# The last stage's first batch spread over its units, its rows loaded first, and the features' low halves ahead of the choices

## The chip, the cores and the metric

One core of a Trainium2 chip runs the whole program in one launch. The metric is the device time of one execution in microseconds, as the median of several runs. TensorE (PE) multiplies, VectorE (DVE), ScalarE (ACT) and GpSimd (POOL) do the rest, and SyncE (SP) issues the transfers. Each engine runs its own instructions in order and waits for the others through semaphores.

## The reference

Two transformer layers with modulated norms work on 8 batches of 512 tokens with 256 features, all in float32: causal attention, a mixture of experts, gated linear attention (GLA) with its own feed-forward, and at last a feed-forward whose hidden values are made sparse. Of each four hidden values only the two with the largest magnitude are kept:

```python
def _sparsify_2to4(h):
    g = h.reshape(B, S, I // 4, 4)
    _, idx = jax.lax.top_k(jnp.abs(g), 2)
    mask = (pos == idx[..., 0:1]) | (pos == idx[..., 1:2])
    return (g * mask.astype(g.dtype)).reshape(B, S, I)
...
h = _layernorm(x, axis=-1) * (1 + cb) + sb
hidden = silu(h @ w_gate) * (h @ w_up)
x = x + gb * (_sparsify_2to4(hidden) @ w_down)
```

Here `w_gate` and `w_up` are 256 x 1024 and `w_down` is 1024 x 256; `cb`, `sb` and `gb` are the scale, shift and gate of the batch.

## The kernel before

**Split numbers.** Every product is made from high and low halves: a float32 value is rounded to a high half by a copy on ScalarE, and the low half is the value less that copy, a subtraction on VectorE (`low`, L71) or on GpSimd. `products` (L61) then issues three matmuls, L64 to L66, for high by high, high by low and low by high.

**Stages.** Four stages run one after the other, each in a block of its own that ends with a barrier and a clearing of semaphores. The third, `gla_stage` (L1473), handles batch after batch in two lanes. In its last step only the feed-forward of batch 7 is left (`back` is set and `now` is not), in six units c = 0 to 5: `gate_up` and `down` on TensorE, `activate` (SiLU, L2020) and `act_high` (L2028) on ScalarE, `hidden` (L2235) on VectorE, `act_low` (L1710) on GpSimd. `down(c)` needs `act_low(c)`; `gate_up(c)` needs `hidden(c - 1)`. At the end stand `sum_up` (L2240) and `last_sum` (L2245, L2246) on VectorE and the store of the rows.

**SpfFront** (L2354), called `following` in that stage, does beside this step what the last stage needs for its batch 0: the norm (`normalise` on VectorE, `norm` on ScalarE), eight transposes on TensorE, the modulation (`modulate`, ScalarE, four passes, of which two give the whole value and two the high half), the low half of the features, and both halves of the gate and up weights of the first five of eight units (`weights_high`, `weights_low`). On which unit c each part hangs is written out by hand in the three loops at L1884, L2048 and L2271.

**The last stage**, `sparse_ffn_stage` (L2438), has for each batch two sets of four units, a unit being 128 of the 1024 hidden values for all 512 tokens. TensorE runs `gate_up` of unit u, 12 matmuls of 512 columns, and then `down` of unit u - 9, 12 matmuls of 256 columns. `gate_up` of unit u needs the `hidden` product of unit u - 2 (VectorE, L2688), since only two units of `gu` lie in PSUM. ScalarE makes the SiLU (`activate`, L2608) and the magnitude (L2612) of each unit. When a set of four is complete, VectorE compares the magnitudes (`flag_neighbours` L2695, `flag_others` L2699 and L2700), counts (`count_wins`, L2705 to L2709), and keeps (`choose`, L2719, four of them); then ScalarE makes the high half of what is kept (`high_of`, L2618) and VectorE the low half (`low_of`, L71).

**The features of the next batch** are made in the same loops: `moments` (L2663 to L2668) and `root` (L2673 to L2678, ten small operations) on VectorE, `norm` (L2625) on ScalarE, `transpose_x` on TensorE after unit 4, `modulate` (L2601, L2602) on ScalarE after unit 5, `hT_low` (L71, out `hTl`) on VectorE in unit 6. `gate_up` of the next batch's unit 0 waits for it. VectorE runs its pieces strictly in the order that the loop at L2738 writes out:

```python
                    if (s, e) == (1, 2):
                        for r in range(rivals):
                            choose(n - 1, r)
                        if b + 1 < B:
                            hT_low(b + 1)
```

In batch 0 some extra work comes in. SyncE loads, in this order, the late gate and up weights of units 5 to 7 (L2520), the down weights (L2521), the rows of batch 1 (L2506), the residual rows and the gate row. ScalarE makes the high halves of the late weights after unit 0 and all eight of the down weights after unit 1 (L2593), GpSimd the low halves behind it (L2539). The raw late weights lie in `kept[0]` and the raw down weights in `kept[1]`, so `choose` must not write there before the halves are made. VectorE has moments(1), root(1) and moments(2) between the products of units 0 and 1.

## Time and profile before

| What | Value |
|---|---|
| Time, median of 3 runs | 2592.56 us (2590.37 to 2593.53) |
| The profiled execution, its own time | 2590.72 us |
| Its span from first to last instruction | 2589.1 us |
| Mean granted TensorE clock | 0.973 |
| TensorE busy | 2426.2 us (94%) |
| VectorE busy | 1911.9 us (74%) |
| ScalarE busy | 1283.3 us (50%) |
| Last stage, first matmul to the end | 2275.71 to 2589.1 us |

The profile is one execution. Times count from the first instruction. A matmul shown with 0.39 us is pipelined: at the full clock (2.4 GHz) such matmuls start 0.23 us apart, at the half clock (1.2 GHz) they show 0.63 us and start 0.43 apart. The list of waits says for whom an engine was idle; the order of time gives each instruction with its start, its length, and in brackets the idle time ahead of it and what ended it.

### The profile page before, as it was taken

To read this page: it belongs to the slowest core of one execution; us is meant where nothing else is said; L and a number is where in the kernel's file an instruction comes from. 1 tells how busy PE (TensorE), PEld (TensorE's weight loads), DVE (VectorE), ACT (ScalarE), POOL (GpSimd) and SP (SyncE) were. 2 spreads that over 40 slices of the span, in tenths; PEclk is the share of its full clock that TensorE was granted. 3 is DMA by queue.
4 is the path that set the end of the run, shared out by engine and by line. 5 is a ranking of instruction groups with operands and counts; after the bars stand their busy time and mean duration, and the time that the engine had idled before them with its cause. 6 is when DMAs were issued, how large, how long until landed. Compare 5 with 4: busy or idle time off the path is not lost. (4 is left out here: it accounts for less than half of the span.)

```text
span 2589.1 us, 44853 instructions
## 1 busy us (share of the span) xinstructions
PE 2426.2 (94%) x15688; PEld 2115.8 (82%) x15688; DVE 1911.9 (74%) x4704; ACT 1283.3 (50%) x2867; POOL 340.0 (13%) x331
## 2 busy tenths in 40 slices
PE   4999999999999999999999999987999999779997
PEld 2999999999999999999998788874776777658887
DVE  4777777777777777777777777876777776469997
ACT  1555555555555555555555333324555455335552
POOL 4710000000000000000220232331222232110000
PEclk7999999999999999999999999996999999889999
DMA  4411112112121121121210111022011000121111
GB/s 137 148 61 58 67 49 76 49 49 80 52 76 49 41 84 49 49 76 49 100 69 21 36 54 50 29 62 70 29 38 40 31 32 19 48 71 35 54 37 45
DMA packets 83545, 146.83 MB, mean 57 GB/s; under 512 B 6448, under 2 KB 60096, under 8 KB 83280
## 3 DMA queue, kind: packets, MB, share of 16 engines
q1 hardware_dynamic: 79888, 133.49, 14.7%
q0 software_dynamic: 3520, 11.54, 1.4%
q8 instruction: 83, 1.36, 0.2%
q14 instruction: 54, 0.44, 0.1%
HBM read 61.02 MB, written 16.88 MB: 30 GB/s over the span
## 5 line engine op out<-in xcount | busy, mean ns | idle before, releaser
L653 ACT ACTIVATE att_probs<-att_probs,att_neg_top 128x128 f32<-128x128 f32 (+3 forms) x512 | 283.4, 555 | 264.6 <-DVE att_neg_top L742 261.5
L742 DVE CUSTOM_DVE_ANT_0 att_probs<-att_work,keep_causal 128x128 f32<-128x128 f32 (+3 forms) x512 | 227.5, 488 | 73.0 <-PE att_work L66 62.2
L71 DVE TENSOR_TENSOR att_probs_tl<-att_work,att_probs_th 128x384 fp32r<-128x384 f32 (+1 forms) x384 | 206.0, 591 | 4.4 <-ACT att_probs_th L665 4.4
L64 PE MATMUL att_proj<-moef_first_hTh,att_staged 128*128 128x512 f32 x512 | 200.7, 392 | 5.7 <-DVE moef_first_hTl L71 3.9
L65 PE MATMUL att_proj<-moef_first_hTl,att_staged 128*128 128x512 f32 x512 | 201.8, 394 | 0.0
L66 PE MATMUL att_proj<-moef_first_hTh,att_staged 128*128 128x512 f32 x512 | 201.7, 394 | 0.0
L633 ACT ACTIVATE att_qkTh<-att_proj 128x512 fp32r<-128x512 f32 x256 | 148.8, 587 | 86.3 <-PE att_proj L66 86.2
L665 ACT ACTIVATE att_probs_th<-att_work 128x384 fp32r<-128x384 f32 (+1 forms) x384 | 174.1, 533 | 23.8 <-PE att_work L537 23.8
L71 DVE TENSOR_TENSOR att_qkTl<-att_proj,att_qkTh 128x512 fp32r<-128x512 f32 x256 | 165.0, 683 | 17.6 <-ACT att_qkTh L633 17.6
L537 PE MATMUL att_work<-keep_ident,att_probs 128*128 128x128 f32 x1280 | 164.0, 275 | 10.2 <-DVE att_probs L750 10.2
L750 DVE TENSOR_SCALAR att_probs<-att_probs,att_inv_total 128x128 f32<-128x128 f32 (+3 forms) x512 | 169.1, 394 | 4.5
L64 PE MATMUL att_work<-att_qkTh 128*128 128x128 f32 (+3 forms) x512 | 165.1, 322 | 3.4 <-DVE att_probs_tl L71 2.0
L65 PE MATMUL att_work<-att_qkTl,att_qkTh 128*128 128x128 f32 (+3 forms) x512 | 165.8, 324 | 0.0
L66 PE MATMUL att_z_ps<-att_probs_th,att_vl 128*128 128x512 f32 (+3 forms) x512 | 165.4, 323 | 0.0
L66 PE MATMUL att_work<-att_qkTh,att_qkTl 128*128 128x128 f32 (+3 forms) x512 | 164.9, 322 | 0.0
L65 PE MATMUL att_z_ps<-att_probs_tl,att_vh 128*128 128x512 f32 (+3 forms) x512 | 164.5, 321 | 0.0
L472 POOL CAST moef_arena<-att_raw 128x512 fp32r<-128x512 f32 x12 | 7.4, 620 | 1172.3 <-DMA att_staged<-moef_arena 1172.3
L64 PE MATMUL att_z_ps<-att_probs_th,att_vh 128*128 128x512 f32 (+3 forms) x512 | 158.4, 309 | 0.0
L559 PE MATMUL att_o_ps<-att_w_oh,att_zTh 128*128 (+1 forms) x512 | 150.2, 293 | 1.4 <-DVE att_zTl L71 1.4
L71 DVE TENSOR_TENSOR att_zTl<-att_z_ps,att_zTh 128x512 fp32r<-128x512 f32 x128 | 88.2, 689 | 83.6 <-ACT att_zTh L642 83.6
L64 PE MATMUL att_proj<-att_w_vh,moef_first_hTh 128*128 (+1 forms) x512 | 149.7, 292 | 0.0
L537 PEld LDWEIGHTS att_work<-keep_ident,att_probs 128*128 128x128 f32 x1280 | 138.3, 140 | 12.8 <-DVE att_probs L750 12.6
(536 smaller groups left out, 7196.5 us busy)
## 6 DMA issues: line engine op xcount, KB each, us to landing
att_staged<-moef_arena SPq DMA_DIRECT2D x128, 512.0 KB, 2.9
att_x_in<-in_x_dram SPq DMA_DIRECT2D x8, 512.0 KB, 5.5
att_raw<-in_wqk_dram POOLq DMA_DIRECT2D x16, 256.0 KB, 3.3
att_x_res<-in_x_dram SPq DMA_DIRECT2D x8, 512.0 KB, 5.0
x<-att_raw SPq DMA_DIRECT2D x8, 512.0 KB, 3.3
moe_residual<-x SPq DMA_DIRECT2D x8, 512.0 KB, 4.6
x<-moey_rows SPq DMA_DIRECT2D x8, 512.0 KB, 3.2
spf_residual<-x SPq DMA_DIRECT2D x8, 512.0 KB, 4.6
```

The costliest lines, as they stand in the source:

```text
L64: nc.tensor.matmul(out, still[0], moving[0], start=start, stop=False, **kw)
L65: nc.tensor.matmul(out, still[0], moving[1], start=False, stop=False, **kw)
L66: return nc.tensor.matmul(out, still[1], moving[0], start=False, stop=stop, **kw)
L71: return nc.vector.tensor_tensor(out, whole, high.bitcast(F32), ALU.subtract)
L472: nc.gpsimd.tensor_copy(high, raw[:, n]).then_inc(front.high, 1)
L537: mm = nc.tensor.transpose(work[:, bank, c:c + P], probs[:, off[i] + j * P:off[i] + (j + 1) * P], ident[:])
L559: mm = nc.tensor.matmul(o_ps[:, t, :], zT[a][i][:, at], w_o[j][:, bass.ds(h, 1), :].rearrange("p o n -> p (o n)"), start=(first and t % 2 ...
L633: nc.scalar.activation(qkT[0][:, w], proj[:, w], ACT.Copy).then_inc(qk_high.sem, 1)
L653: nc.scalar.activation(row, row, ACT.Exp, bias=neg_top[:, i:i + 1], scale=-1.0, accum_out=total[:, i:i + 1]).then_inc(exp_done.sem, 1)
L665: nc.scalar.activation(probs_t[0][:, lo:hi], work[:, bank, 0:hi - lo], ACT.Copy).then_inc(pt_high.sem, 1)
L742: nc.vector.tensor_tensor_reduce(out=probs[:, off[i]:off[i + 1]], in0=work[:, bank, col:col + n], in1=keep["causal"][:, S - n:S], scale=-s ...
L750: ins = nc.vector.tensor_scalar(row, row, inv_total[:, i:i + 1], None, ALU.mult)
```

## The change

Three things are done.

In the third stage's last step, the transposes follow unit 2 and not unit 3; the modulation is made in two calls, one after unit 2 and one after unit 3, and not in one after unit 4; the high halves of the weights come after units 4 and 5 and not 2, 3 and 4; on VectorE the low half of the features comes ahead of the last product and all five low halves of the weights behind it.

In batch 0 of the last stage, the rows of batch 1 are loaded first; the high halves of the eight down weights are made after units 1, 2 and 4, three, three and two at a time; VectorE has moments(1) after product 1, the root after product 2 and moments(2) after product 3; the norm comes ahead of the magnitude of unit 3; the transposes follow unit 5. The first choice waits for the three late weights' low halves only.

In every batch, VectorE makes the low half of the next batch's features ahead of the four choices of unit 6, not behind them.

```diff
--- before.py
+++ after.py
@@ -1889,7 +1889,7 @@
                         down(*back, c - 2)
                     if back:
                         gate_up(*back, c)
-                    if c == 3 and not now:
+                    if c == 2 and not now:
                         following.transpose(pe)
 
             first = (lanes[0], 0)
@@ -2052,9 +2052,9 @@
                     if not now:
                         if c == 1:
                             following.norm(act)
-                        if c == 4:
-                            following.modulate(act)
-                        following.weights_high(act, ((), (), (0, 1), (2, 3), (4,), ())[c])
+                        if c in (2, 3):
+                            following.modulate(act, c - 2)
+                        following.weights_high(act, ((), (), (), (), (0, 1), (2, 3, 4))[c])
                     if now and c == 1:
                         silu_of_gates(*now)
                     if coming and c == 3:
@@ -2291,14 +2291,12 @@
                     masked(*now, 1)
                 if back:
                     hidden(*back, 3)
-                if not now:
-                    following.weights_low(dve, (0, 1))
                 if now:
                     states(*now, 1, chunks - 1)
                 if back:
                     hidden(*back, 4)
                 if not now:
-                    following.weights_low(dve, (2, 3))
+                    following.low_of_features(dve)
                 if coming:
                     first_root(*coming)
                     root_norm(coming[0], coming[0].hn, coming[0].pre, rms1_root, coming[0].hn_done)
@@ -2311,8 +2309,7 @@
                 if back and not now:
                     hidden(*back, 5)
                 if not now:
-                    following.low_of_features(dve)
-                    following.weights_low(dve, (4,))
+                    following.weights_low(dve, range(following.units))
                 if back and (coming or not now):
                     sum_up(*back)
                 if now:
@@ -2412,16 +2409,14 @@
         pe.wait_ge(self.normed, 1)
         transpose_rows(self.nc, self.ps, self.x, self.keep["ident"]).then_inc(self.in_psum, 1)
 
-    def modulate(self, act):
+    def modulate(self, act, k):
         act.wait_ge(self.in_psum, 1)
-        for k in range(KD):
-            scale, shift = (self.keep["mod"][:, 1, n * KD + k, 0:1] for n in (CB, SB))
-            self.nc.scalar.activation(self.whole[:, k, :], self.ps[:, k, :], ACT.Identity, bias=shift, scale=scale)
-            ins = self.nc.scalar.activation(self.hT[0][:, k, :], self.ps[:, k, :], ACT.Identity, bias=shift, scale=scale)
-        ins.then_inc(self.hT_whole, 1)
+        scale, shift = (self.keep["mod"][:, 1, n * KD + k, 0:1] for n in (CB, SB))
+        self.nc.scalar.activation(self.whole[:, k, :], self.ps[:, k, :], ACT.Identity, bias=shift, scale=scale)
+        self.nc.scalar.activation(self.hT[0][:, k, :], self.ps[:, k, :], ACT.Identity, bias=shift, scale=scale).then_inc(self.hT_whole, 1)
 
     def low_of_features(self, dve):
-        dve.wait_ge(self.hT_whole, 1)
+        dve.wait_ge(self.hT_whole, KD)
         low(self.nc, self.hT[1][:], self.whole, self.hT[0][:]).then_inc(self.hT_ready, 1)
 
     def weights_high(self, act, units):
@@ -2517,9 +2512,9 @@
 
             for s, count in ((x_loaded[0], 16), (rooted, 1), (normed, 1), (in_psum, 1), (hT_whole, 1), (hT_ready, 1)):
                 sp.sem_inc(s, count)
+            load(1)
             sp.dma_start(kept[0][:, 0:late, :], io["sp_in"][:, front.units:, :]).then_inc(w_loaded, 16)
             sp.dma_start(raw_down, io["sp_down"]).then_inc(down_loaded, 16)
-            load(1)
             load_residual(0)
             sp.wait_ge(keep["x3_stored"].sem, keep["x3_stored"].done(B // 2 - 1))
             for b in range(B + 3):
@@ -2579,16 +2574,21 @@
             for u in range(B * units + lag):
                 if u < B * units:
                     gate_up(u // rivals, u % rivals)
-                    if u % units == rivals and u + rivals < B * units:
+                    if u % units == rivals + (u < units) and u + rivals < B * units:
                         transpose_x(u // units + 1)
                 if u >= lag:
                     down((u - lag) // rivals, (u - lag) % rivals)
 
         @block.scalar
         def _(act):
+            raw_pieces = {(0, 0): (0, late), (0, 1): (late, late + 3), (0, 2): (late + 3, late + 6), (1, 0): (late + 6, late + 8)}
+
             def weights_high(lo, hi):
-                act.wait_ge(*((w_loaded, 16) if lo < late else (down_loaded, 16)))
                 for n in range(lo, hi):
+                    if n == 0:
+                        act.wait_ge(w_loaded, 16)
+                    if n == late:
+                        act.wait_ge(down_loaded, 16)
                     dst, _, src = split_pieces(n)
                     nc.scalar.activation(dst, src, ACT.Copy).then_inc(w_high, 1)
 
@@ -2635,12 +2635,12 @@
                     if (s, e) == (1, 3):
                         for r in range(rivals):
                             high_of(n - 1, r)
+                    if (n, e) == (0, 3):
+                        norm(1)
                     magnitude(n, e)
-                    if n == 0 and e == 0:
-                        weights_high(0, late)
-                    if n == 0 and e == 1:
-                        weights_high(late, late + units)
-                    if (s, e) == (0, 2) and b + 1 < B:
+                    if b == 0:
+                        weights_high(*raw_pieces.get((s, e), (0, 0)))
+                    if (s, e) == (0, 2) and 0 < b < B - 1:
                         norm(b + 1)
                     if (s, e) == (1, 1) and b + 1 < B:
                         modulate(b + 1)
@@ -2715,7 +2715,7 @@
                 s = n % sets
                 op, bound = ((ALU.is_ge, 2.0), (ALU.is_ge, 1.0), (ALU.is_le, 0.0), (ALU.is_le, 1.0))[e]
                 if n < sets and e == 0:
-                    dve.wait_ge(w_low, late + units)
+                    dve.wait_ge(w_low, late + n * units)
                 ins = nc.vector.scalar_tensor_tensor(kept[s][:, e, :], score[:, e, :], bound, hid[s][:, e, :], op, ALU.mult)
                 ins.then_inc(kept_done, 1)
 
@@ -2739,11 +2739,14 @@
                 b, s = n // sets, n % sets
                 for e in range(rivals):
                     hidden(n, e)
+                    if (n, e) == (0, 1):
+                        moments(1)
+                    if (n, e) == (0, 2):
+                        root(1, 1)
+                    if (n, e) == (0, 3):
+                        moments(2)
                     if (s, e) == (0, 0):
-                        if b == 0:
-                            moments(1)
-                            root(1, 1)
-                        if b + 2 < B:
+                        if b > 0 and b + 2 < B:
                             moments(b + 2)
                         if n >= 1:
                             flag_neighbours(n - 1)
@@ -2770,10 +2773,10 @@
                         flag_others(n - 1)
                         count_wins(n - 1)
                     if (s, e) == (1, 2):
+                        if b + 1 < B:
+                            hT_low(b + 1)
                         for r in range(rivals):
                             choose(n - 1, r)
-                        if b + 1 < B:
-                            hT_low(b + 1)
                     if (s, e) == (1, 3):
                         for r in range(rivals):
                             low_of(n - 1, r)
```

## Rows read from the trace of the kernel before

**Rows 1.** Waits of TensorE in the last stage: us in total, times, longest.
```profile
PE spf_gu L64 <- DVE spf_hTl L71: 7.0, 4, 4.6
```

**Rows 2.** Windows, batches 0 and 1: length; PE, PEld, DVE, ACT, POOL busy; clock; DMA.
```profile
2275.70:2314.30 38.60, 28.23 (x105) 22.28 (x105) 21.12 (x49) 19.24 (x38) 9.35 (x11) 0.85 0.33 112
2314.30:2349.40 35.10, 34.82 (x189) 30.07 (x189) 31.71 (x60) 17.42 (x31) 0.00 (x0) 0.95 0.05 16
```

**Rows 3.** Order of time on TensorE at the holes: start, length, line, idle before.
```profile
2283.65 0.39 PE L64 MATMUL spf_gu<-spff_hTh,glaf_weightsh 128*128 128x512 f32 x1
...
2292.33 0.79 PE L64 MATMUL spf_gu<-spff_hTh,spff_acth 128*128 128x512 f32 x1 [5.72 <-DVE spf_hid L2688]
...
2314.28 0.50 PE L64 MATMUL spf_gu<-spf_hTh,glaf_weightsh 128*128 128x512 f32 x1 [4.63 <-DVE spf_hTl L71]
...
2384.86 0.50 PE L64 MATMUL spf_gu<-spf_hTh,glaf_weightsh 128*128 128x512 f32 x1 [0.79 <-DVE spf_hTl L71]
```

**Rows 4.** Order of time on VectorE in batch 0.
```profile
2284.34 1.41 DVE L2663 BATCH_NORM_STATS2 spf_stats<-spf_x 128x6 f32<-128x256 f32 x4 [1.96 <-DMA spf_x<-x]
...
2286.20 1.24 DVE L2668 TENSOR_SCALAR spf_var_eps<-spf_mv 128x4 f32<-128x4 f32 x1
...
2291.58 0.69 DVE L2688 TENSOR_TENSOR spf_hid<-spf_silu,spf_gu 128x512 f32<-128x512 f32 x1
...
2304.87 0.69 DVE L2688 TENSOR_TENSOR spf_hid<-spf_silu,spf_gu 128x512 f32<-128x512 f32 x1 [0.92 <-ACT spf_silu L2608]
...
2310.59 2.49 DVE L2719 SCALAR_TENSOR_TENSOR spf_kept<-spf_score,spf_hid 128x512 f32<-128x512 bf16 x4
2313.00 1.22 DVE L71 TENSOR_TENSOR spf_hTl<-spf_xn,spf_hTh 128x1024 fp32r<-128x1024 f32 x1
```

**Rows 5.** Order of time on ScalarE in batch 0.
```profile
2282.41 0.63 ACT L2612 ACTIVATE spf_mag<-spf_hid 128x512 f32<-128x512 f32 x1 [0.76 <-DVE spf_hid L2688]
2282.95 1.66 ACT L2593 ACTIVATE spf_w_lateh<-spf_kept 128x512 fp32r<-128x512 f32 x3
2284.51 0.57 ACT L2608 ACTIVATE spf_silu<-spf_gu 128x512 f32<-128x512 f32 x1
...
2292.84 2.54 ACT L2593 ACTIVATE spf_w_downh<-spf_kept 128x256 fp32r<-128x256 f32 x8
...
2297.16 2.06 ACT L2625 ACTIVATE spf_xn<-spf_x,spf_shift,spf_rstd 128x256 f32<-128x256 f32 x4
```

**Rows 6.** DMA issues at the stage's start: size of one, us to landing.
```profile
spf_kept<-in_sp_down_dram SPq DMA_DIRECT2D x1, 1024.0 KB, 6.7
...
spf_kept<-in_sp_in_dram SPq DMA_DIRECT2D x1, 768.0 KB, 4.6
```

**Rows 7.** Order of time at the third stage's end, all engines, not in sequence.
```profile
2260.88 0.40 PE L66 MATMUL gla_X<-gla_hTh,gla_weightsl 128*128 128x512 f32 x1
...
2267.19 0.58 PE L1871 MATMUL gla_Y<-gla_weightsh,gla_acth 128*128 128x256 f32 x1 [3.56 <-POOL gla_actl L1710]
...
2263.45 0.59 ACT L2020 ACTIVATE gla_t<-gla_X 64x512 f32<-64x512 f32 x1
...
2265.50 1.64 POOL L1710 TENSOR_TENSOR gla_actl<-glaf_last_y,gla_acth 128x512 fp32r<-128x512 f32 x1 [3.60 <-ACT gla_acth L2028]
2265.93 1.76 DVE L71 TENSOR_TENSOR spff_actl<-glal_rows,spff_acth 128x512 fp32r<-128x512 f32 x1
2270.16 1.23 DVE L2240 TENSOR_TENSOR glaf_last_y<-gla_Y,gla_h 128x1024 f32<-128x1024 f32 x1 [2.48 <-PE gla_Y L1871]
```

**Rows 8.** Order of time in batch 2: a VectorE product, the modulation's last pass.
```profile
2361.53 0.69 DVE L2688 TENSOR_TENSOR spf_hid<-spf_silu,spf_gu 128x512 f32<-128x512 f32 x1 [2.28 <-ACT spf_silu L2608]
...
2378.70 0.78 ACT L2602 ACTIVATE spf_hTh<-spf_out,keep_mod 128x512 fp32r<-128x512 f32 x1
```

**Rows 9.** Order of time on TensorE, an earlier idle of 2 us.
```profile
1771.12 0.50 PE L64 MATMUL gla_X<-glaf_weightsh,spff_hTh 128*128 128x512 f32 x1 [2.01 <-ACT glal_area L1986]
...
1772.62 0.63 PE L66 MATMUL gla_X<-glaf_weightsh,spff_hTl 128*128 128x512 f32 x1
```

## The prediction

> **What bounds the kernel now.** The change touches only the hand-over from the third stage (the gated linear attention with its feed-forward) to the last one (the sparse feed-forward), and the last stage itself, so I read only the time after 2230 us. Batches are counted from 0. First the list of whom TensorE waits for in the last stage [rows 1]: the largest is the low half of the features, before the odd batches (7.0 us, 4.6 of it before batch 1). The windows by batch [rows 2] then say where it is slack: in batch 0 TensorE is busy 28.2 of 38.6 us, in batch 1 nearly throughout but at a mean clock of 0.95, the mark of a restart at the half clock. Later batches are full at TensorE except for a wait at the start (0.79 us before batch 3) [rows 3]. So TensorE bounds the stage where it is fed; the first batch is bound by something else. The order of time on TensorE [rows 3] shows its two holes there: 5.72 us before unit 3, and 4.63 before batch 1. The rows of VectorE and ScalarE [rows 4, 5] say what fills them.
>
> **Hole one, the first batch.** VectorE has the moments of batches 1 and 2 and a root queued between the products of units 0 and 1. It waits for the rows until 2284.3 and reaches the second product only at 2291.58 [rows 4], though the SiLU for it ended at 2285.1 [rows 5]. After the change product 1 comes directly after product 0, so it ends at about 2285.8, before TensorE ends unit 2 (2292.33 - 5.72 = 2286.6) [rows 3]. The wait is gone, and so is the half clock behind it: unit 3 starts at 0.79 us a matmul where unit 2 was at 0.39, and that unit lost about 2.4 us.
>
> I walk the new order on the old clock (the stage's first matmul stays at 2275.7). A unit takes 2.8 us at full clock (unit 2 from 2283.65 to 2286.6, whose matmuls start 0.23 apart) [rows 3]. TensorE alone would end units 3 to 7 and the eight transposes (0.9) at 2301.5. The other arm goes through VectorE and ScalarE. The two moments and the root took 2291.58 - 2284.34 = 7.24 us, of which 1.1 is one small operation that took 1.24 instead of 0.17 beside GpSimd, so a moment costs 2.05 and the root 2.0 [rows 4]. Moments(1): 2285.8 to 2288.4 with half of such a block. Product 2: 2289.0. Root(1): 2291.0. ScalarE meanwhile: magnitudes 0.6 each, three halves of the down weights at a time for 0.95 (eight took 2.54), SiLU 0.55; so SiLU 3 ends at 2291.0, product 3 at 2291.7. The norm (2.06) now stands ahead of magnitude 3 and ends at 2293.1; magnitude 3 and SiLU 4 follow, product 4 ends at 2295.0 and product 5 at 2297.5. Modulation (four, some 0.67 apart, the last of such a four in [rows 8]) runs to 2300.9, SiLU 6 to 2301.5. VectorE spends 4.5 us on flags and counts behind product 5 (from 2304.87 plus a product of 0.6 to 2309.99, where another product stands, and then the choices at 2310.59) [rows 4], so product 6 ends at 2302.6. Now the low half of the features (1.15) comes ahead of the four choices (2.4): 2303.8. Batch 1 starts there and not at 2314.3: 10.5 us less. Blocks by GpSimd, whose down-weight pieces now fall beside the root's ten small operations, can take back 1.3; I take 9.8 (range 9.2 to 10.5).
>
> **What is moved past queues.** The rows' load now stands ahead of two weight loads on SyncE. The 768 KB of late weights landed 4.6 us after issue and the 1024 KB 6.7 [rows 6]; with 512 KB more in front (the three together took until 2284.3 [rows 4], some 1.5 us for 512 KB) the late weights land near 2281.8. ScalarE wants them at 2282.95 [rows 5], so nothing waits; SiLU 1, and behind it product 1 and unit 3, stand behind that wait, so each us beyond 2283.8 would cost one. The down weights must be there by 2286.4 and come by 2284.3. Rows first by itself is worth nothing here: VectorE reaches them only at 2285.8, and even in third place they had landed.
>
> **The hand-over.** TensorE ended unit 5 of the third stage's last feed-forward at 2260.88 + 0.40, but ScalarE came to its SiLU only at 2263.45, behind four modulations and a weight piece [rows 7]. These are now spread over earlier units; in front of that SiLU stand two weight pieces (0.55 each), which begin where the modulation began. The SiLU starts at about 2261.3, 2.15 us sooner, and with it product 5, GpSimd's low half and the last down product (2267.19, then 2265.05). That product ran at half clock after 3.56 us idle; after 1.7 us it may stay at full clock, and then takes 1.45 instead of 2.9. VectorE, though, now has five weight halves (0.62 each) between product 5 and the sum that waits for the down product. They run from 2262.6 to 2265.7, or to 2266.9 with one block of 1.1 like that of the row of 1.76 us [rows 7]. The sum, which started at 2270.16, starts at 2266.9 (down at full clock) or 2268.1 (half clock). Gain 3.2 or 2.1; zero at worst, if GpSimd is held until VectorE is through all five (2265.7 + 1.6 + 2.9 at the half clock). I take 3.2 because the idle that remains is half the one that cost the clock. The transposes move from unit 3 to unit 2 of the same feed-forward and move 0.8 us of TensorE with them; they cost the same there.
>
> The rows show the port: GpSimd took 1.64 us over the low half that began inside a VectorE operation, and VectorE 1.76 over one that began inside GpSimd's [rows 7], against 0.69 for a product of as many elements [rows 4]. The Trainium skill, "SBUF — State Buffer", section "SBUF: two separate sides", calls this an exclusive lock, held for the whole instruction by whichever of GpSimd and a VectorE operation with two SBUF inputs starts first. It speaks against putting five such operations beside GpSimd's last piece. By that rule GpSimd waits for at most the rest of one of them and VectorE for one whole GpSimd operation, the 2266.9 above; without it the sum would have been ready for at 2265.7 and the down product would decide, 3.6 us gained.
>
> **Batch 1 and the steady ones.** Batch 1 took 35.1 us [rows 2]; at a mean clock of 0.95, which is 1.75 us of it; with the small wait at its end gone too, at full clock it takes some 33.2. The new idle ahead of it is 2.3 us. After 2.01 us idle elsewhere the clock fell about a us after the restart (matmuls of 0.63) [rows 9], so I let it fall here too and count only 0.4; if it does not, 1.9. Before batches 3 to 7 the wait of 0.79 and the slow first matmul (0.50 for 0.39) vanish [rows 3]: 0.9 each, 4.5 in five. What takes the place of this wait: the low half ends 2.4 us sooner, TensorE is ready 0.8 sooner, so TensorE is the bound and VectorE has 1.6 us in hand; it had 2.28 of idle before one product of every batch [rows 8]. The choices end 1.15 later, exactly where the low half ended, and the next product stands where it stood. The high halves on ScalarE follow them by 0.6 and end as VectorE comes to need the first. The wait for modulation now stands ahead of the choices. Modulation ended at 2379.5 (2378.70 + 0.78), and the place where the low half will stand opened at 2381.2: 1.7 us to spare [rows 8].
>
> **Sum.** 9.8 + 3.2 + 0.4 + 4.5 = 17.9, call it 18. The profiled execution took 2590.7 us, 1.6 around its span of 2589.1; the median of the runs is 1.8 above it. So 2572.7 against the profiled one, 2574.5 against the median of 2592.56.
>
> **Rivals.** (1) *The tight loop moves to VectorE or the choices.* If the choices' 1.15 us reach the kept halves that the down products wait for, or VectorE's 1.6 in hand is not there, the 4.5 go and at most 1.15 a batch comes back: gain 18 - 4.5 - 0 to 3, time 2579.5 to 2582. For it: VectorE is nearly full in batch 1 (31.7 of 35.1 us) [rows 2]. Against: 2.28 idle in the others. 0.08. (2) *The late weights or rows land late* (the loads overlap, so an order of issue need not be one of arrival): if the 768 KB come with the last of the three at 2284.3, 0.5 to 1.4 lost, at 2288, 5 lost: 2575 to 2580. 0.06. (3) *The hand-over gives nothing*, GpSimd being held: 2577.7; 0.08. (4) *Rows first does nothing*: the change doesn't do what its first words say, yet the time is the same, as said; inside the forecast. (5) *Slower.* The low half's wait for modulation now blocks the choices, products and kept halves behind it. It decides once modulation ends more than 1.7 + 1.6 us later than now against VectorE. Then every one of six batches is longer by the rest, and to eat the other 13.5 us too, modulation must be late by 3.3 + 13.5/6 = 5.5 us, which would give 2594 and more from there on. Modulation is 2.7 us altogether and follows product 5, as before: 0.02. The forecast itself: 0.76.
>
> The range: best case 3.6 + 10.5 + 1.9 + 4.5 = 20.5 with a us of spread between runs, 2571 down to 2570.5; worst case of the bounds 1 + 9.2 + 0.3 + 3.5 = 14, and rival 1: 2578.6 to 2580.5. A measurement here can tell about 0.2%, 5.2 us. Faster by more than that 0.95, within 0.03, slower 0.02.
>
> **What would show it.** Right: no wait for a product before unit 3 of the first batch; about 2.3 us before batch 1; no wait for the features' low half before batches 2 to 7, a period of 34.6 where it was 35.5 (2349.4, the end of batch 1 in [rows 2], to 2384.86 in [rows 3]); the stage's first matmul 3 us sooner, the last SiLU of the third stage near 2261.3. Wrong: a DMA as releaser of a ScalarE weight half or of the moments; TensorE waiting for kept halves within a batch; the last down product of the third stage after 2266; VectorE waiting for modulation in front of the low half.

## The result and the profile after

| | Before | After |
|---|---|---|
| Median | 2591.58 us, 4 runs (2590.37 to 2593.53) | 2573.36 us, 4 runs (2571.66 to 2578.28) |
| The profiled execution, its own time | 2590.72 us | 2578.28 us |
| Its span | 2589.1 us | 2576.7 us |

The ratio is 0.9936, with a 95% interval of 0.9923 to 0.9948: faster by 18.2 us, or 0.6%. The median lies 1.1 us under the forecast of 2574.5 and inside its range. The profiled execution, however, is the slowest of its four runs and gained only 12.4 us against its counterpart. A landmark in the order of time on SyncE's queue explains that: the store of batch 6's rows in the third stage, a place that the change does not touch. In the kernel before:

```profile
2228.66 0.37 SPq L1647 DMA_DIRECT2D x<-gla_t  x1
```

In the kernel after:

```profile
2234.60 0.37 SPq L1647 DMA_DIRECT2D x<-gla_t  x1
```

The profiled execution of the changed kernel came there 5.9 us late, in a part of the program that is the same. Over all profiles of this study that store was issued anywhere from 2228.3 to 2236.6. So I compare lengths from this landmark on; for the changed kernel's two profiles they agree within 0.3 us. The table is worked out from the order of time on SyncE and TensorE. "Hand-over" is from the landmark to the last stage's first matmul, a batch from its first matmul to that of the next one, "rest" from batch 7's first matmul to the end.

| Kernel | hand-over | batch 0 | batch 1 | batches 2 to 6, each | rest | last stage | landmark to end |
|---|---|---|---|---|---|---|---|
| before | 47.05 | 38.57 | 35.10 | 35.47 | 62.34 | 313.39 | 360.44 |
| after | 43.79 | 30.65 | 33.31 | 34.42 | 62.25 | 298.31 | 342.10 |
| after, a second profile | 43.78 | 30.40 | 33.33 | 34.42 | 62.35 | 298.18 | 341.96 |
| low half behind again | 42.81 | 32.10 | 35.92 | 35.47 | 62.52 | 307.92 | 350.73 |
| hand-over undone | 44.76 | 30.37 | 33.31 | 34.42 | 62.51 | 298.29 | 343.05 |
| batch 0 undone | 43.74 | 35.84 | 33.31 | 34.42 | 62.57 | 303.82 | 347.56 |
| rows third | 43.86 | 30.51 | 33.31 | 34.42 | 62.19 | 298.11 | 341.97 |
| GpSimd after the root | 43.79 | 28.47 | 34.66 | 34.42 | 62.47 | 297.70 | 341.49 |
| three mends | 44.68 | 26.73 | 34.66 | 34.42 | 62.49 | 295.98 | 340.66 |
| two mends | 43.76 | 27.42 | 34.65 | 34.42 | 62.24 | 296.41 | 340.17 |
| kept busy | 43.78 | 26.46 | 34.66 | 34.42 | 62.58 | 295.80 | 339.58 |

From the landmark to the end the changed kernel takes 18.3 us less, which is what the medians show: 3.3 in the hand-over, 7.9 in batch 0, 1.8 in batch 1, 1.05 in each of five batches. First the list of TensorE's waits from 2255 us on, kernel after (total, times, longest):

```profile
...
PE spf_gu L64 <- DVE spf_hTl L71: 3.1, 1, 3.1
PE gla_Y L1871 <- POOL gla_actl L1710: 2.2, 2, 1.6
PE spf_gu L64 <- DVE spf_hid L2688: 1.8, 1, 1.8
```

Against [rows 1], the wait for the low half is left before batch 1 alone, 3.1 instead of 4.6 us, and is gone before all later batches. The wait for a product inside batch 0 is down from the 5.72 us of [rows 3] to 1.8, at another unit. The windows of batches 0 and 1 (length; PE, PEld, DVE, ACT, POOL busy; clock; DMA), against [rows 2]:

```profile
2278.39:2309.04 30.65, 25.82 (x104) 20.49 (x104) 20.32 (x45) 17.07 (x34) 9.94 (x11) 0.91 0.40 140
2309.04:2342.35 33.31, 33.31 (x188) 28.91 (x189) 32.59 (x62) 18.74 (x33) 0.00 (x0) 1.00 0.05 17
```

Batch 1 now runs wholly at the full clock. The order of time on TensorE at the holes and at batch 3's start, against [rows 3]:

```profile
2296.66 0.47 PE L64 MATMUL spf_gu<-spff_hTh,spf_w_lateh 128*128 128x512 f32 x1 [1.77 <-DVE spf_hid L2688]
...
2309.04 0.50 PE L64 MATMUL spf_gu<-spf_hTh,glaf_weightsh 128*128 128x512 f32 x1 [3.07 <-DVE spf_hTl L71]
...
2376.66 0.28 PE L2569 MATMUL spf_out<-spf_w_downh,spf_kept1l 128*128 128x256 f32 x1
2376.77 0.39 PE L64 MATMUL spf_gu<-spf_hTh,glaf_weightsh 128*128 128x512 f32 x1
```

The 5.72 us before unit 3 are gone; 1.77 stand before unit 5. Batch 3 starts without a gap. VectorE in batch 0 (its order of time), against [rows 4]:

```profile
2287.97 0.69 DVE L2688 TENSOR_TENSOR spf_hid<-spf_silu,spf_gu 128x512 f32<-128x512 f32 x1 [2.74 <-ACT spf_silu L2608]
...
2291.05 0.69 DVE L2688 TENSOR_TENSOR spf_hid<-spf_silu,spf_gu 128x512 f32<-128x512 f32 x1
2291.65 0.75 DVE L2673 TENSOR_SCALAR spf_rstd<-spf_var_eps 128x4 int32<-128x4 int32 x1
...
2292.84 0.71 DVE L2677 SCALAR_TENSOR_TENSOR spf_rstd<-spf_root_tmp,spf_rstd 128x4 f32<-128x4 f32 x1
2293.58 0.67 DVE L2675 TENSOR_TENSOR spf_root_tmp<-spf_rstd 128x4 f32<-128x4 f32 x1
2294.28 0.66 DVE L2676 SCALAR_TENSOR_TENSOR spf_root_tmp<-spf_root_tmp,spf_var_eps 128x4 f32<-128x4 f32 x1
...
2295.83 0.68 DVE L2688 TENSOR_TENSOR spf_hid<-spf_silu,spf_gu 128x512 f32<-128x512 f32 x1
...
2302.23 1.64 DVE L2699 TENSOR_TENSOR spf_flags<-spf_mag 128x1024 bf16<-128x1024 f32 x1
...
2307.77 1.22 DVE L71 TENSOR_TENSOR spf_hTl<-spf_xn,spf_hTh 128x1024 fp32r<-128x1024 f32 x1
2308.91 2.49 DVE L2719 SCALAR_TENSOR_TENSOR spf_kept<-spf_score,spf_hid 128x512 f32<-128x512 bf16 x4
```

GpSimd beside it:

```profile
2290.24 2.14 POOL L2534 TENSOR_TENSOR spf_w_downl<-spf_kept,spf_w_downh 128x256 fp32r<-128x256 f32 x3
2292.79 2.13 POOL L2534 TENSOR_TENSOR spf_w_downl<-spf_kept,spf_w_downh 128x256 fp32r<-128x256 f32 x3 [0.41 <-ACT spf_w_downh L2593]
```

The second product comes straight from its SiLU, with no moments or root ahead of it, and the low half stands ahead of the choices, as the change says. The root took from 2291.65 to 2295.83, 4.2 us, where I had 2.0: four of its small operations last 0.66 to 0.75 instead of 0.16, while GpSimd makes its down-weight pieces. ScalarE's norm waits for it (order of time, against [rows 5]):

```profile
2295.95 2.08 ACT L2625 ACTIVATE spf_xn<-spf_x,spf_shift,spf_rstd 128x256 f32<-128x256 f32 x4 [2.14 <-DVE spf_shift L2678]
```

The DMA issues, against [rows 6] (size, us to landing):

```profile
spf_kept<-in_sp_down_dram SPq DMA_DIRECT2D x1, 1024.0 KB, 7.6
spf_kept<-in_sp_in_dram SPq DMA_DIRECT2D x1, 768.0 KB, 5.6
```

Both come a us later after their issue than before, and nothing waits for either. The end of the third stage, all engines, not in sequence, against [rows 7]:

```profile
2271.11 0.39 PE L1871 MATMUL gla_Y<-gla_weightsh,gla_acth 128*128 128x256 f32 x1 [1.60 <-POOL gla_actl L1710]
...
2267.29 0.59 ACT L2020 ACTIVATE gla_t<-gla_X 64x512 f32<-64x512 f32 x1
...
2269.35 1.71 POOL L1710 TENSOR_TENSOR gla_actl<-glaf_last_y,gla_acth 128x512 fp32r<-128x512 f32 x1 [1.53 <-ACT gla_acth L2028]
...
2268.63 2.97 DVE L71 TENSOR_TENSOR glaf_weightsl<-gla_t,glaf_weightsh 128x512 fp32r<-128x512 f32 x3
...
2272.83 1.22 DVE L2240 TENSOR_TENSOR glaf_last_y<-gla_Y,gla_h 128x1024 f32<-128x1024 f32 x1
```

The last SiLU starts 32.69 us after the landmark, where it was 34.79. The last down product runs at the full clock after 1.60 us idle, and the sum starts 38.23 after the landmark instead of 41.50. VectorE comes to it straight from its weight halves, without a wait.

### The profile page after: what moved, and what is told of

Its sections match the earlier page's. It is cut to its first block and busy times, and to the rows that moved or that the text cites. A ratio compares the mean times of both kernels' runs of the same rounds, so it can differ in the third digit from the quotient of the medians.

```text
span 2576.7 us, 44854 instructions
## 1 busy us (share of the span) xinstructions
PE 2426.7 (94%) x15688; PEld 2116.8 (82%) x15688; DVE 1913.0 (74%) x4704; ACT 1284.3 (50%) x2867; POOL 340.2 (13%) x331
```

## The experiments

My theory after this: 18.3 us are the sum of three parts that hardly touch one another; what batch 0 lacks of the forecast is GpSimd's hold on the root's operations; and batch 1 gained more because the clock did not fall. The rivals: the batches' gain is something other than the order of low half and choices; the root is slow for a reason of its own; rows first is what made batch 0 short; the gain hung on modulation being early by luck.

**Low half behind the choices again.** One part of the diff taken back:

```diff
                     if (s, e) == (1, 2):
-                        if b + 1 < B:
-                            hT_low(b + 1)
                         for r in range(rivals):
                             choose(n - 1, r)
+                        if b + 1 < B:
+                            hT_low(b + 1)
```

> The changed kernel with the low half of the features behind the four choices again, in every batch; all else as changed. If the order of these two pieces on VectorE is what took away the waits: TensorE waits 0.8 us again before batches 2 to 7, its first matmul there shows 0.50 us, six batches are longer by 0.9 each, and batch 1 starts 2.4 us later (a wait of 5.5 instead of 3.07), with a restart at the half clock that costs 1.5 more. The last stage, from its first matmul to the end, is 298.3 us in the changed kernel and would be 307 to 308 here. Rival (VectorE or the choices bound the batch, so the order is worth nothing): 298 to 300.

Median 2582.95 us in 10 runs, ratio 0.9968 (0.9956 to 0.9981). The waits of TensorE, from 2255 us on:

```profile
PE spf_gu L64 <- DVE spf_hTl L71: 7.8, 4, 5.5
...
PE spf_gu L64 <- DVE spff_hTl L71: 1.9, 3, 0.8
```

All the waits of before are back, and the last stage is 9.6 us longer than with the change: 1.45 in batch 0, 2.6 in batch 1, 1.05 in each of five, and 0.3 in the rest. After the 5.45 us before batch 1 the clock is again at the lower level (0.50 from 2303.48 to 2307), which is in the 2.6. In batch 0 the loss should be the choices' 2.4 us; the missing 1.0 is the clock at the stage's start, which had a mean of 0.83 over the first 9.58 us here and of 0.72 in the changed kernel. As windows, first this kernel's, then the changed one's:

```profile
2271.38:2280.96 9.58, 9.58 (x35) 7.66 (x36) 1.65 (x4) 3.52 (x7) 2.45 (x2) 0.83 0.96 335
```

```profile
2278.39:2287.97 9.58, 9.58 (x31) 7.61 (x32) 0.69 (x2) 3.27 (x6) 1.48 (x2) 0.72 0.94 340
```

At the same clock the exchange of the two blocks would be worth 10.6 us here, over half of the whole gain.

**The hand-over undone.** The third stage's parts of the diff taken back, the last stage as changed:

```diff
-                    if c == 2 and not now:
+                    if c == 3 and not now:
                         following.transpose(pe)
...
-                        if c in (2, 3):
-                            following.modulate(act, c - 2)
-                        following.weights_high(act, ((), (), (), (), (0, 1), (2, 3, 4))[c])
+                        if c == 4:
+                            for k in range(KD):
+                                following.modulate(act, k)
+                        following.weights_high(act, ((), (), (0, 1), (2, 3), (4,), ())[c])
...
-                    following.weights_low(dve, range(following.units))
+                    following.low_of_features(dve)
+                    following.weights_low(dve, (4,))
```

> The changed kernel with the part in the third stage undone: transposes after unit 3, modulation in one piece after unit 4, weight halves on units 2 to 4, as before the change. Theory (that SiLU of the last unit was late behind the modulation): from the store of batch 6's rows to the first matmul of the last stage 47.0 us as in the kernel before, against 43.8 in the changed one; last product of GpSimd starts 2.1 us later; the last stage itself stays at 298.3. Rival (TensorE's clock, not the order on ScalarE, made the difference): 1.5 us or less.

Median 2578.26 us in 4 runs, ratio 0.9944 (0.9923 to 0.9965). The last stage is unchanged (298.29 against 298.31), so the two parts are separate. The hand-over came out 2.2 us shorter than expected, 44.76 for 47.0, and TensorE's order of time says why:

```profile
2266.57 0.38 PE L1871 MATMUL gla_Y<-gla_weightsh,gla_acth 128*128 128x256 f32 x1 [3.59 <-POOL gla_actl L1710]
```

The wait is that of before, 3.56 in [rows 7], 3.59 here; there the product started at 0.58 us a matmul, here it runs at the full clock. That is 1.3 us. Another 1.0 comes from the half clock that follows the third stage's last attention part: in the 12 us from 2 us behind the landmark, the mean granted clock was 0.73 in this kernel, 0.62 before. The kernel with the low half behind had 0.73 there too, with the changed order, and its hand-over took 42.81 us against 43.79. The order of work alone is then worth 3.3 - 1.3 = 2.0 us, the 2.1 by which the last SiLU moved, and the clock the rest.

**Batch 0 undone.** Moments, root, norm, weight pieces and transposes of batch 0 where they were; rows first, low half first and the shorter wait of the first choice kept. The part on VectorE:

```diff
-                    if (n, e) == (0, 1):
-                        moments(1)
-                    if (n, e) == (0, 2):
-                        root(1, 1)
-                    if (n, e) == (0, 3):
-                        moments(2)
                     if (s, e) == (0, 0):
-                        if b > 0 and b + 2 < B:
+                        if b == 0:
+                            moments(1)
+                            root(1, 1)
+                        if b + 2 < B:
                             moments(b + 2)
...
```

> The changed kernel with batch 0 of the last stage as before (moments, root and moments between products 0 and 1, all eight down-weight halves after unit 1, transposes after unit 4, norm behind magnitude 2); the rows are still loaded first and the low half of the features still comes first. Theory (the queue ahead of product 1 made the hole, not the load): the wait for a product before unit 3 is back, 4.5 to 5.7 us with a half-clock restart behind it; first matmul to batch 1 in 35 to 37 us against 30.65 in the changed kernel. Rival (the rows' load was the cause, so loading them first is enough): 31 to 32 us.

Median 2580.28 us in 4 runs, ratio 0.9947 (0.9928 to 0.9965). The wait before unit 3 is back:

```profile
PE spf_gu L64 <- DVE spf_hid L2686: 5.3, 1, 5.3
```

Batch 0 takes 35.84 us, 5.2 more than with the change, and all else stays. From the kernel before to this one the last stage loses 313.39 - 303.82 = 9.6 us, which is the exchange without the spread batch 0; from this one to the changed kernel 5.5, which is the spread. With the spread in place the exchange was worth 9.6 to 10.6, above: the two hardly depend on each other. The moves within batch 0 were taken back together only, so what each of them is worth alone isn't shown.

**Rows third.** The load of batch 1's rows behind the two weight loads again:

```diff
-            load(1)
             sp.dma_start(kept[0][:, 0:late, :], io["sp_in"][:, front.units:, :]).then_inc(w_loaded, 16)
             sp.dma_start(raw_down, io["sp_down"]).then_inc(down_loaded, 16)
+            load(1)
```

> The changed kernel with the rows of batch 1 loaded third again, behind the two weight loads. Theory (VectorE reaches these rows 10.2 us after the stage's first matmul, when they have landed in either place): first matmul to batch 1 in 30.6 us as before, no DMA ahead of the moments. Rival (rows first is what opened batch 0): the moments wait for the DMA and the period is 32 us or more.

One run: 2572.66 us, batch 0 30.51 us where the changed kernel had 30.65 and 30.40. The moments started at once behind product 1, at 2282.93, with no wait. Rows first is worth nothing here.

**GpSimd after the root.** One wait more on GpSimd, so that its down-weight pieces begin behind the root:

```diff
             for n in range(late + units):
+                if n == late:
+                    pool.wait_ge(rooted, 2)
                 pool.wait_ge(w_high, n + 1)
```

> The changed kernel with one wait more: GpSimd starts the low halves of the down weights only when root(1) is done. Theory (each of four small operations of the root was held 0.5 to 0.6 us by a GpSimd piece, and the root took 4.2 us instead of 2.0): the root takes 2.0, product 3 comes 2.2 us sooner, the wait of 1.77 before unit 5 is gone, and batch 1 starts 1.5 to 2.2 us sooner, 28.5 to 29.2 us after the first matmul. Later operations of VectorE with two SBUF inputs (the flags) may be held instead, up to 0.6 each. Rival (ScalarE's order, with the norm ahead of magnitude 3, sets the time): 30.2 or more.

Median 2572.46 us in 4 runs, ratio 0.9912 (0.9892 to 0.9933). VectorE's order of time, the root's first and last operation, the product behind it, and the flags:

```profile
2286.97 0.16 DVE L2675 TENSOR_SCALAR spf_rstd<-spf_var_eps 128x4 int32<-128x4 int32 x1
...
2288.94 0.16 DVE L2680 SCALAR_TENSOR_TENSOR spf_shift<-spf_mv,spf_rstd 128x4 f32<-128x4 f32 x1
2289.15 0.69 DVE L2690 TENSOR_TENSOR spf_hid<-spf_silu,spf_gu 128x512 f32<-128x512 f32 x1
...
2292.93 2.09 DVE L2697 TENSOR_TENSOR spf_flags<-spf_mag 128x1536 bf16<-128x1536 f32 x1
...
2296.68 1.22 DVE L2702 TENSOR_TENSOR spf_flags<-spf_mag 128x512 bf16<-128x512 f32 x1
```

The root takes 2.2 us, each operation 0.16, and the wait before unit 5 is gone. That the root is slow by itself is excluded. The pieces now hold flags instead, 2.09 us for 1.75 and 1.22 for 0.68. Batch 0 drops to 28.47, 2.2 less, as expected. But the last stage gained only 0.6: batch 1 grew from 33.31 to 34.66. Its first unit on TensorE, the product that the second unit needs, and the second unit's first matmul, in order of time:

```profile
2303.43 0.63 PE L64 MATMUL spf_gu<-spf_hTh,glaf_weightsh 128*128 128x512 f32 x1
...
2304.74 0.68 DVE L2690 TENSOR_TENSOR spf_hid<-spf_silu,spf_gu 128x512 f32<-128x512 f32 x1
...
2306.92 0.39 PE L64 MATMUL spf_gu<-spf_hTh,glaf_weightsh 128*128 128x512 f32 x1
```

The last two in the changed kernel:

```profile
2311.32 0.68 DVE L2688 TENSOR_TENSOR spf_hid<-spf_silu,spf_gu 128x512 f32<-128x512 f32 x1
...
2312.05 0.50 PE L64 MATMUL spf_gu<-spf_hTh,glaf_weightsh 128*128 128x512 f32 x1
```

After 2.98 us idle the clock fell to the lower level 0.6 us into unit 0 (matmuls of 0.63 us), where after 3.07 in the changed kernel it had stayed. The second unit starts 4.45 us after the first (2306.92 - 2302.47), in the changed kernel 3.01. Its product had ended 1.5 us before, so no engine held it up but TensorE's own clock: the 1.35 us of batch 1 are the price of the half clock.

**The changed kernel again**, beside the next three:

> The changed kernel itself, once more, as the measure for the next one on the same chip and for what varies between two profiles of one kernel. Theory: the periods of the last stage repeat within 0.1 us (30.65, 33.31, then 34.42 five times); only what hangs on TensorE's clock after an idle of 1.5 to 6 us can differ, by 1 to 1.5 us a place. Median 2570 to 2576 us.

Median 2573.14 us in 6 runs, ratio 0.9932 (0.9917 to 0.9947). The last stage differs by 0.13 from the first profile, the wait before batch 1 is 3.06 us, and the clock stays full.

**Modulation late.** Four passes of ScalarE over the same data, into a tile that nobody reads, ahead of every modulation in the last stage:

```diff
                 act.wait_ge(in_psum, b + 1)
+                for k in range(2 * KD):
+                    nc.scalar.activation(spare[:, k, :], turned[(b + 1) % 2][:, k % 2, :], ACT.Identity, scale=2.0)
                 for k in range(KD):
```

> The changed kernel with four more passes on ScalarE ahead of each modulation, into a spare tile (2.7 us a batch), to price the slower rival of the prediction. By that rival's sum, modulation may end 1.7 + 1.6 = 3.3 us later before TensorE waits, so nothing happens: 34.42 a batch. Against it: SiLU 6 stands behind the modulation on ScalarE, and product 6 behind it and ahead of the low half; in the trace of the changed kernel that chain has 0.6 us in hand, and TensorE 1.6, so 2.7 more would cost 0.5 to 0.6 a batch in the five steady ones (34.9 to 35.1), about 0.8 in batch 1 and 1.7 in batch 0: 5 us in all.

One run: 2585.95 us. The last stage took 303.89, 5.6 more than with the change. The four passes were to be 2.7 us; they delay modulation by 1.9 (2409.62 to 2411.53 below). By rival 5's sum, 3.3 us of delay were to be had for nothing; here 1.9 already cost. ScalarE and VectorE in order of time ahead of batch 4, and TensorE's first matmul of that batch:

```profile
2409.62 2.04 ACT L2600 ACTIVATE spf_spare<-spf_out 128x512 f32<-128x512 f32 x4
2411.53 0.81 ACT L2604 ACTIVATE spf_xn<-spf_out,keep_mod 128x512 f32<-128x512 f32 x1
...
2414.18 0.65 ACT L2611 ACTIVATE spf_silu<-spf_gu 128x512 f32<-128x512 f32 x1
...
2414.91 0.69 DVE L2691 TENSOR_TENSOR spf_hid<-spf_silu,spf_gu 128x512 f32<-128x512 f32 x1 [1.48 <-issue]
...
2416.79 0.50 PE L64 MATMUL spf_gu<-spff_hTh,glaf_weightsh 128*128 128x512 f32 x1 [1.20 <-DVE spff_hTl L71]
```

Not the low half waits first, but the product ahead of it: its SiLU stands behind modulation on ScalarE and ends at 2414.83. (The view puts the product's idle time of 1.48 us down to "issue", to no engine.) In hand are the 1.6 us between the low half's end and TensorE's need and what the product itself can give, not 1.7 + 1.6. Batches 3 and 5 took 35.86 and 35.84 us, batches 2, 4 and 6 34.42, 34.54 and 34.52: in batch 3 VectorE came to the sums 1.5 us later after the batch's start than in batch 2 (2410.82 - 2380.93 against 2374.94 - 2346.51), which uses up the margin. The odd batches hold the root of two batches, 2.2 us of VectorE in batch 3 of the changed kernel (2386.65 to 2388.83), and the even ones from 2 on none; that this is the reason isn't shown. Batch 0 took 31.45 us and batch 1, behind an idle of 4.06 us and at the half clock, 34.65. So the total is near the 5 us expected, but not batch by batch, and with a smaller delay than it was worked out from: that is luck.

**Three mends.** The wait of GpSimd, the scores of batch 0 moved behind the low half, and two of the weight halves at the hand-over ahead of the last product of the third stage:

```diff
...
                 if not now:
                     following.low_of_features(dve)
+                    following.weights_low(dve, (0, 1))
...
-                    following.weights_low(dve, range(following.units))
+                    following.weights_low(dve, range(2, following.units))
...
                             hT_low(b + 1)
+                        if b == 0:
+                            scores(0)
                         for r in range(rivals):
                             choose(n - 1, r)
```

> The changed kernel with three mends that the traces point to: GpSimd starts the down weights' low halves only behind root(1); in batch 0 the two score operations (1.3 us) come behind the low half of the features; in the third stage two of the five weight low halves move into the 1.24 us in which VectorE is idle ahead of the last product. Theory: first matmul to batch 1 in 27.4 to 27.8 us (28.47 with the first mend alone, 30.65 without), and batch 1 in 33.3 us if the clock stays full, 34.7 if it falls as it did with the first mend alone; store of batch 6's rows to the last stage's first matmul 43.3 to 43.7 instead of 43.8. In all 2 to 3.5 us faster than the changed kernel. Rival (the restart at half clock takes back what an earlier start of batch 1 gives): within 1.5 us of the changed kernel.

Median 2576.78 us in 6 runs, ratio 0.9932 (0.9915 to 0.9949). The last stage went down to 295.98 (0.7 us of its batch 0, against the next kernel, is a clock of 0.80 for 0.73 over the first 9.58 us), but the hand-over, expected at 43.3 to 43.7, grew by 0.9 to 44.68. VectorE and TensorE there (order of time):

```profile
2262.07 2.22 DVE L71 TENSOR_TENSOR glaf_weightsl<-gla_t,glaf_weightsh 128x512 fp32r<-128x512 f32 x2
...
2267.07 0.38 PE L1871 MATMUL gla_Y<-gla_weightsh,gla_acth 128*128 128x256 f32 x1 [2.23 <-POOL gla_actl L1710]
```

The two halves take 2.22 us instead of 1.2, held by GpSimd's piece of 2261.59, and the product behind them starts only at 2264.31; the place that I chose as a mend lies beside GpSimd too. This mend is a loss.

**Two mends**, the same without it:

> The changed kernel with the first two of the three mends: GpSimd's down-weight halves behind root(1), and the two score operations of batch 0 behind the low half of the features; the third stage as changed. Theory (the third mend lost 0.9 us, since a weight half was held by GpSimd ahead of the last product): store of batch 6's rows to first matmul 43.8 us again, first matmul to batch 1 in 26.7, batch 1 in 33.3 or 34.7 us by the clock after its restart; last stage 294.6 or 296.0. Rival (what batch 0 gains is given back by the clock): the median is within 1.5 us of the changed kernel's 2573.

Median 2572.02 us in 6 runs (2571.39 to 2573.0), ratio 0.9917 (0.9902 to 0.9933), the hand-over back at 43.76, the last stage 1.9 us shorter than the changed kernel's. Batch 0 was expected in 26.7 and took 27.42: the 26.73 of the three mends had the higher clock at the stage's start. That the time is better than the changed kernel's is in the trace (340.17 against 342.0 from the landmark); the two intervals overlap, so the timings don't tell them apart. Batch 1 takes 34.65 here as well, at the full clock. TensorE's order of time, and the window from batch 1's start:

```profile
2301.11 0.50 PE L64 MATMUL spf_gu<-spf_hTh,glaf_weightsh 128*128 128x512 f32 x1 [1.89 <-DVE spf_hTl L71]
...
2305.44 0.51 PE L64 MATMUL spf_gu<-spf_hTh,glaf_weightsh 128*128 128x512 f32 x1 [1.29 <-DVE spf_hid L2690]
```

```profile
2301.11:2305.00 3.89, 3.04 (x12) 2.17 (x12) 3.85 (x7) 1.99 (x4) 0.00 (x0) 1.00 0.02 4
```

Here the second unit of batch 1 waits, at the full clock, 1.29 us for the buffer that the last product of batch 0 frees. That product ends behind the low half, the moved scores and the choices, at 2305.38, 4.3 us after the batch's start; in the changed kernel it ended 3.0 us after it. In the three mends it ended 4.3 us after the start too, and there the clock had fallen after 1.86 us idle: at the half clock the second unit came 0.2 us behind the product, and batch 1 took 34.66. So with the moved scores the half clock costs nothing, as VectorE is the bound of that spot at either clock. With GpSimd after the root alone it is not: there the same 34.66 us are the clock.

That takes most of the worth from the second mend. By an estimate, GpSimd after the root would take 28.47 + 33.31 = 61.8 us for batches 0 and 1 if its clock stayed up as in the changed kernel; the two mends took 27.42 + 34.65 = 62.1 at the full clock. So moving the scores starts batch 1 1.05 us sooner (28.47 - 27.42) and, at the full clock, makes it 1.3 us longer (34.65 - 33.31). No run shows the first mend with the full clock in batch 1.

**Kept busy.** The two mends, and 16 matmuls at the hand-over and 7 before batch 1 whose results nobody reads, so that TensorE idles less. The unused matmuls:

```diff
+                    if not now:
+                        pe.wait_ge(following.hT_whole, KD)
+                        for _ in range(16):
+                            nc.tensor.matmul(following.ps[:, 0, :], back[0].hT[0][:, 0, 0:P], back[0].hT[0][:, 0, :], start=True, stop=True)
...
+                    if u == units - 1:
+                        for _ in range(7):
+                            nc.tensor.matmul(turned[1][:, 0, :], hT[0][0][:, 0, 0:P], hT[0][0][:, 0, :], start=True, stop=True)
```

> The same two mends, and TensorE kept busy through its two idle stretches: 16 matmuls without use behind the last down product of the third stage (3.7 us of the 5.6 idle there, into a bank that is read no more) and 7 behind unit 7 of batch 0 (1.6 us). Theory (the half clock after these stretches is what costs, and work in them keeps it full): unit 0 of the last stage runs at the full clock and batch 1 starts 24.3 us after the first matmul instead of 26.7, batch 1 takes 33.3 us; last stage 292.2 us, some 4 to 6 us faster than the changed kernel in all. Rival (the 1.8 us that remain idle are enough for the clock to fall, or the matmuls push the next unit back): no better than the two mends alone.

Median 2573.23 us in 6 runs, ratio 0.992 (0.9903 to 0.9937). The windows around the start of the last stage, whose first matmul is at 2279.60:

```profile
2273.00:2279.60 6.60, 4.60 (x26) 3.62 (x24) 4.69 (x5) 0.00 (x0) 0.00 (x0) 1.00 0.13 44
2279.60:2282.00 2.40, 2.40 (x9) 1.93 (x10) 0.00 (x0) 0.00 (x0) 0.00 (x0) 0.82 0.63 151
2282.00:2284.00 2.00, 2.00 (x6) 1.59 (x5) 0.00 (x0) 0.12 (x1) 0.00 (x0) 0.50 1.01 387
```

TensorE had only 2.0 us idle there instead of 5.6, started at the full clock, and fell to the lower level all the same, 1.5 us into unit 0 (2281.1), in which it was busy throughout. Batch 0 won 1.0 us against the two mends, not the 3.1 I had hoped for, and the last stage took 295.80 us where 292.2 were expected; the medians don't tell the two kernels apart. Before batch 1 only 0.18 us were idle and the clock stayed up, and the batch still took 34.66: there too its second unit waited, 1.27 us, for the last product of batch 0.

## Why the prediction came out so

By its own steps:

- **The hand-over, 3.2 us: 3.26.** The SiLU moved by 2.1 us (2.15 said). With the landmark's 5.94 us added, the sum was to start at 2272.84 and started at 2272.83. VectorE's first three weight halves took 2.97 us, that is 1.1 more than three times 0.62, and GpSimd's piece beside them 1.71, where the one at 2256.83 had taken 1.30. That agrees with the exclusive lock on the shared port of which the Trainium skill, "SBUF — State Buffer", section "SBUF: two separate sides", speaks. Where I went wrong is the reason for the clock: I took it that half the idle keeps it up. The kernel with this part undone ran the product at the full clock after 3.59 us. So nothing shows that the new order earned those 1.3 of the 3.26 us, and in the size of this term there is luck; the order alone gave 2.0, near the 2.1 on record for the half clock.
- **The first batch, 9.8 us (9.2 to 10.5): 7.9, outside its own bounds.** The step that failed is the last one, "Blocks by GpSimd ... can take back 1.3". They took 2.6. The walk was right up to the root: with the 2.69 us by which this profile's stage starts later, product 2 was to end at 2291.7 and the root to start there, and it started at 2291.65; from there on each product is 2.1 to 2.6 us late. The root's operations are eleven in the trace (one at L2673, three times three at L2675 to L2677, one at L2678), and not ten; four of them waited for a GpSimd piece each, at 0.5 to 0.6 us: 2.15 us. One flag operation, 1.64 for 1.22 us, added 0.4. With GpSimd behind the root, batch 0 took 28.47 us, near the 28.1 of the walk without blocks (2303.8 - 2275.7). I had read the price from one operation of 1.24 us in [rows 4], which lay beside the last of three GpSimd pieces only (they ended at 2287.41, the operation at 2287.44). Here GpSimd has six pieces in two rows of three, and the second row held three of the root's operations one after another. What I got wrong is how often a piece holds one of them.
- **Batch 1, 0.4 us: 1.8.** The failed step is "so I let it fall here too". The idle was even longer than predicted, 3.07 for 2.3 us, and the clock stayed. The other price that I named, 1.9, is what came. Which of the two it would be did not follow from the idle time: with GpSimd behind the root it was 2.98 us, the clock fell, and the gain was the 0.4 on record (35.10 - 34.66).
- **The steady batches, 0.9 each: 1.05.** The mechanism held, as the first experiment shows. The term is mis-sized because idle is counted from the end of the last matmul: it lasts 0.28, while in an unbroken row the next one starts 0.11 or 0.12 us after its start (2376.66 and 2376.77 above). A gap of 0.79 so costs 0.79 + 0.16 + 0.09, the last for the slow first matmul. Right was that nothing else moved up: the low half ends at 2375.2, TensorE needs it at 2376.77, 1.6 us in hand.
- **Rows first, nothing: nothing**, and no DMA wait. The late weights landed 5.6 us after their issue at 2278.83, so at 2284.4; ScalarE wanted them at 2285.80. I had 2282.95 - 2281.8 = 1.15 us to spare there, and it was 1.4.
- **Slower, 0.02.** It did not come, but its point of decision was wrong: not 3.3 us later, but before 1.9, since the product's SiLU also stands behind modulation.

The total of 17.9 for 18.3 is thus better than its terms: 1.9 too much in batch 0, and 1.4 + 0.8 too little elsewhere, cancelled. That the total is so near is luck.

## What to carry to other kernels

When one engine's block of work separates the two things that a neighbour waits for, price the exchange from the wait that ends last, and look for what stands next: here 1.6 us of VectorE. Count how many short operations of VectorE lie beside a row of GpSimd's pieces, and take one piece's rest for each of the several, not for one. Two causes can give one length, here 34.66 us from the clock in one kernel and from VectorE in the next: look at what ends last before you name the cause. After a change, measure from a landmark upstream of it: here 6 us of an untouched stage would have hidden a third of the gain.

## Not expected of the hardware

The length of an idle time of TensorE did not decide its clock. It stayed at the upper level (2.4 GHz) after 3.04 to 3.08 us before batch 1 in four profiles, after 1.89 and 2.22 us there in two others, and after 3.59 in the third stage; it fell to the lower (1.2 GHz) after 2.98 and 1.86 us at the same place before batch 1, and after 3.56 in the third stage of the kernel before. With unused matmuls ahead of the stage it fell in the midst of full work. At the last stage's start, where every kernel but that one restarts at the lower level, the mean over the first 9.58 us was 0.72 to 0.83, worth 1 us. No run here was made to find what did decide it; it stays open. So does why batch 6's rows of the third stage come up to 8 us apart between executions of the same instructions.
